# Rewriting the layer-1 linear attention of a two-layer gated block: weight centring, norms as scales, and an unrolled turn

## The diff under test

The row means of a projection are taken off by centring the rows of the weights and the dense bias once, at the start of the second stage; the squares of k, v and y are then summed on ScalarE, and q keeps its mean and variance on VectorE. Gamma and beta of v go into the per-head sums, those of k stay on VectorE, and the mask goes into the value scale. Keys and values have a PSUM bank each, the tiles of the current batch are read in place, the stream transposes read pairs of runs once, and the order of dense rows is permuted to fit. Finished rows are handled a turn later, and all turns are unrolled. What is removed is shown only in part.

```diff
...
     choose(1)
+    pool.wait_ge(c_w_in, 16 * C_LOADS)
+    for r in range(2):
+        ch.step(pool_.tensor_scalar(gated_rows[:, r, :], norm_rows[:, r, :], gates[:, 1:2], 1.0, ALU.mult,
+                                    ALU.mult))
+        for dt in range(ND):
+            ch.step(pool_.tensor_tensor(own_rows[:, r, dt, :], norm_rows[:, r, P * dt:P * dt + P],
+                                        head_block[:, :], ALU.mult))
+    ch.step(pool_.tensor_tensor(em_cols[:, :, 0], em[:, :], em[:, :], ALU.mult))
+    ch.step(pool_.tensor_copy(em_cols[:, :, 1], em[:, :]))
+    ch.wait()
+    pool.sem_inc(c_rows, 1)
...
+    def q_rstd(b):
+        need(pool, c_qss, b + 1)
+        ch.step(pool_.tensor_tensor(sq_q[:, 1, :], mv_q[:, :, 1], eps6[:, 0:NT], ALU.add))
+        ch.wait()
+        pool_.tensor_tensor(sq_q[:, 0, :], sq_q[:, 1, :], half[:, 0:NT], ALU.pow).then_inc(c_qr, 1)
+    def kv_rstd(b):
+        rstd(sq_kv[:, :, :, :], c_kvss, b + 1, None)
+        ch.wait()
+        need(pool, c_vm, b)
+        need(pool, c_sum_ps, b)
+        at = slice(NT * b, NT * b + NT)
+        pool_.tensor_tensor(v_scale[:, :], sq_kv[:, 0, :, 1], em_cols[:, at, 0], ALU.mult)
+        pool_.tensor_copy(v_ones[:, :, :, P:], em_cols[:, at, :].unsqueeze(2).broadcast_to([P, NT, ND, 2]))\
+            .then_inc(c_kvr, 1)
...
     def add_beta(b):
...
+        need(pool, n_h, B + b + 1)
+        xt = x_all[:, NT * b:NT * b + NT, :]
+        ch.step(pool_.tensor_tensor(xt, xt, gated_rows[:, 1:2, :].broadcast_to([P, NT, D]), ALU.add))
...
+        ch.wait()
+        xt = x_all[:, NT * b:NT * b + NT, :]
         pool_.tensor_tensor(xt, xt, y_c[:, :, :], ALU.add).then_inc(c_x, 1)
...
     copy_v(0)
     add_bias(0)
+    dve.wait_ge(c_w_in, 16 * C_LOADS)
+    rows8 = late[:, :].rearrange("p (r n) -> p r n", n=D)
+    ch.step(dve_.tensor_reduce(mean_c[:, 0:8], rows8, AX, ALU.add))
+    ch.step(dve_.tensor_reduce(mean_c[:, 8:9], norm_rows[:, 2, :], AX, ALU.add))
+    ch.wait()
+    ch.step(dve_.tensor_scalar(mean_c[:, :], mean_c[:, :], -1.0 / D, None, ALU.mult))
+    ch.wait()
+    dve_.tensor_scalar(norm_rows[:, 2, :], norm_rows[:, 2, :], mean_c[:, 8:9], None, ALU.add)
+    dve_.tensor_tensor(rows8, rows8, across(mean_c[:, 0:8], D), ALU.add).then_inc(c_ready, 1)
     for b in range(B):
         maximum(b, 0)
         maximum(b, 1)
...
+    token_norm(B - 1, 2 * B - 1)
+    def q_stats(b):
         need(dve, c_q_ps, b + 1)
...
+        for t in range(NT):
+            ch.step(dve_.bn_stats(stat_q[:, t, :], banks[1][:, D * t:D * t + D]))
+        ch.wait()
+        for t in range(NT):
+            last = dve_.bn_aggr(mv_q[:, t, :], stat_q[:, t, :])
+        last.then_inc(c_qss, 1)
...
+    def keys(b):
+        need(dve, c_kvr, b + 1)
+        need(dve, c_sum_ps, b)
+        for t in range(NT):
+            ch.step(dve_.scalar_tensor_tensor(t_c[:, t, :], banks[2][:, D * t:D * t + D], sq_kv[:, 0, t, 0:1],
+                                              norm_rows[:, 0, :], ALU.mult, ALU.mult))
+        ch.wait()
+        ch.step(dve_.tensor_tensor(t_c[:, :, :], t_c[:, :, :],
+                                   norm_rows[:, 1:2, :].broadcast_to([P, NT, D]), ALU.add))
+        ch.wait()
+        dve_.tensor_scalar(kp_c[:, :, :], t_c[:, :, :], 0.0, 1e-6, ALU.max, ALU.add).then_inc(c_kp, 1)
...
-            at = S * dt + P
-            dve_.tensor_tensor(kv_own[:, dt, :], banks[5][:, S * dt:at], head_block[:, :], ALU.mult)
-            last = dve_.tensor_tensor(k_own[:, dt, :], banks[5][:, at:at + 1].broadcast_to([P, P]),
-                                      head_block[:, :], ALU.mult)
+            ch.step(dve_.tensor_tensor(kv_own[:, dt, 0:P], banks[0][:, S * dt:S * dt + P],
+                                       own_rows[:, 0, dt, :], ALU.mult))
+            ch.step(dve_.tensor_scalar(k_own[:, dt, :], head_block[:, :],
+                                       banks[0][:, S * dt + P + 1:S * dt + P + 2], None, ALU.mult))
+        ch.wait()
+        for dt in range(ND):
+            last = dve_.scalar_tensor_tensor(kv_own[:, dt, 0:P], own_rows[:, 1, dt, :],
+                                             banks[0][:, S * dt + P:S * dt + P + 1], kv_own[:, dt, 0:P],
+                                             ALU.mult, ALU.add)
...
-                runs = banks[bank][:, S * dt:S * dt + S].rearrange("p (r n) -> p n r", n=DC).unsqueeze(2)
-                to = turned_c[:, i, DC * dt:DC * dt + DC, :].rearrange("p n (a r) -> p n a r", a=2)
-                ch.step(dve_.transpose(to, runs.broadcast_to([P, DC, 2, DC])))
-                if i and dt == 0:
-                    ch.step(dve_.tensor_scalar(den_c[:, 0, :], turned_c[:, 0, :, 0], parity[:, 0:1], 1e-6,
-                                               ALU.mult, ALU.add))
+                runs = banks[bank][:, S * dt:S * dt + S].rearrange("p (r q c) -> p q c r", q=HP_C, c=2)
+                ch.step(dve_.transpose(turned_c[:, i, dt, :, :].rearrange("p q (c r) -> p q c r", c=2), runs))
             ch.wait()
-        ch.step(dve_.scalar_tensor_tensor(den_c[:, 0, :], turned_c[:, 0, :, DC], parity[:, 1:2],
-                                          den_c[:, 0, :], ALU.mult, ALU.add))
+            if i == 0:
+                dens = turned_c[:, 0, :, :, :].rearrange("p a q (h e) -> p (a q) h e", e=DC)[:, :, :, 0]
+                ch.step(dve_.tensor_scalar(den_c[:, 0, :, :, :].rearrange("p a q h -> p (a q) h"), dens, 1e-6,
+                                           None, ALU.add))
+                ch.wait()
+                ch.step(dve_.reciprocal(den_c[:, 1, :, :, :].rearrange("p a q h -> p (a q h)"),
+                                        den_c[:, 0, :, :, :].rearrange("p a q h -> p (a q h)")))
...
-        att = att_c[:, :, :].rearrange("p k (n e) -> p (k n) e", e=DC)
-        turned = turned_c[:, 1, :, :]
-        ch.step(dve_.tensor_scalar(att, turned[:, :, 0:DC], parity[:, 0:1], None, ALU.mult))
-        ch.wait()
-        ch.step(dve_.reciprocal(den_c[:, 1, :], den_c[:, 0, :]))
-        ch.step(dve_.scalar_tensor_tensor(att, turned[:, :, DC:], parity[:, 1:2], att, ALU.mult, ALU.add))
-        ch.wait()
-        dve_.tensor_tensor(att, att, across(den_c[:, 1, :], DC), ALU.mult).then_inc(c_att, 1)
...
+        for dt in range(ND):
+            last = dve_.tensor_tensor(att_c[:, dt, :, :].rearrange("p h (q e) -> p q h e", e=DC),
+                                      turned_c[:, 1, dt, :, :].rearrange("p q (h e) -> p q h e", e=DC),
+                                      den_c[:, 1, dt, :, :].unsqueeze(3).broadcast_to([P, HP_C, 2, DC]),
+                                      ALU.mult)
+        last.then_inc(c_att, 1)
...
+    def out_bias(b):
...
+        dve_.tensor_tensor(y_c[:, :, :], banks[5][:, :].rearrange("p (t n) -> p t n", n=D),
+                           norm_rows[:, 2:3, :].broadcast_to([P, NT, D]), ALU.add).then_inc(c_yb, 1)
...
+        need(dve, c_yr, b + 1)
+        for t in range(NT):
+            last = dve_.scalar_tensor_tensor(y_c[:, t, :], y_c[:, t, :], sq_y[:, 0, t:t + 1],
+                                             gated_rows[:, 0, :], ALU.mult, ALU.mult)
+        last.then_inc(c_yg, 1)
...
+    for i in range(-2, B + 2):
+        if 0 <= i - 1 < B:
+            out_bias(i - 1)
+        if 0 <= i + 1 < B:
+            keys(i + 1)
+            queries(i + 1)
+        if 0 <= i < B:
             divide(i)
...
+        if i + 2 < B:
+            q_stats(i + 2)
+        if 0 <= i + 1 < B:
             own_sums(i + 1)
...
+        if 0 <= i - 1 < B:
+            out_norm(i - 1)
+        if 0 <= i - 2:
+            row_norm(i - 2)
+        if 0 <= i - 1 < B:
+            row_stats(i - 1)
...
     def copy_ctxT(b):
         need(act, c_cT_ps, b + 1)
+        need(act, c_kv_ps, b)
         act_.activation(ctxT[:, :, :], banks[0][:, :].rearrange("p (k n) -> p k n", n=S), ACT.Copy)\
             .then_inc(c_cT, 1)
...
+    def kv_squares(b):
+        need(act, c_kv_ps, b + 1)
         need(act, c_kp, b)
...
+        need(act, c_kvr, b)
         for t in range(NT):
             for w in range(2):
...
+                last = act_.activation(junk_act[:, 2 * t + w, :], banks[2 + w][:, D * t:D * t + D], ACT.Square,
+                                       accum_out=sq_kv[:, 0, t, w:w + 1])
+        last.then_inc(c_kvss, 1)
...
+    def masked_values(b):
+        need(act, c_kvr, b + 1)
+        need(act, c_sum_ps, b)
+        for t in range(NT):
+            last = act_.activation(v_ones[:, t, :, 0:P], banks[3][:, D * t:D * t + D].rearrange("p (a n) -> p a n", n=P),
+                                   ACT.Copy, scale=v_scale[:, t:t + 1])
+        last.then_inc(c_vm, 1)
...
+    def out_squares(b):
+        need(act, c_yb, b + 1)
+        need(act, c_yg, b)
+        for t in range(NT):
+            last = act_.activation(junk_act[:, 4 + t, :], y_c[:, t, :], ACT.Square, accum_out=sq_y[:, 0, t:t + 1])
+        last.then_inc(c_yss, 1)
...
+    pe.wait_ge(c_ready, 1)
+    def turn_ctx(b):
```

(150 more changed lines are left out.)

300 lines of the change are left out of this document (101 added, 199 removed).

## The computation

```python
def _L1_xattn_ref(q, k, v, mask, wq, wk, wv, ln_gamma, ln_beta, dense_w, dense_b):
    ...
    em = mask[:, None, :, None]
    qh = _split_heads(_layernorm(q @ wq, ln_gamma, ln_beta))
    kh = _split_heads(_layernorm(k @ wk, ln_gamma, ln_beta))
    vh = _split_heads(_layernorm(v @ wv, ln_gamma, ln_beta))
    q_prime = jax.nn.relu(qh) + EPS_K
    k_prime = (jax.nn.relu(kh) + EPS_K) * em
    vh = vh * em
    kv = jnp.einsum('bhnd,bhne->bhde', k_prime, vh)
    z = 1.0 / (jnp.einsum('bhnd,bhd->bhn', q_prime, k_prime.sum(axis=-2)) + EPS_K)
    att = jnp.einsum('bhnd,bhde,bhn->bhne', q_prime, kv, z)
    att = att.reshape(bsz, -1, D_MODEL)
    out = att @ dense_w + dense_b
    return _layernorm(out, ln_gamma, ln_beta)
...
x = x + jnp.tanh(g_xattn[1]) * _L1_xattn_ref(_layernorm(x, axis=-1), ctx_1024, ctx_1024, mask_BxS2_ff1, ...)
x = x + jnp.tanh(g_ffn[1]) * _L1_ffn_ref(_layernorm(x, axis=-1), L1_ffn_gate_w, L1_ffn_experts)
```

## Baseline

| | before |
|---|---|
| time, median of 3 runs | 864.0 us |
| profiled execution, own time | 865.05 us |
| its span | 863.2 us |
| TensorE busy | 716.6 us (83%) |
| VectorE busy | 508.1 us (59%) |
| ScalarE busy | 379.7 us (44%) |
| GpSimd busy | 373.3 us (43%) |
| mean granted TensorE clock | 0.907 |
| layer-1 attention, first transpose to first column sum | 580.3 to 771.5 us |

### Its profile

How to read it: one execution, slowest core, us unless ns; L and a number is a source line. 1 busy time by engine, 2 the same in 40 slices (tenths; PEclk the granted TensorE clock), 3 DMA queues, 4 the chain that set the end, 5 groups by cost and what they waited for, 6 DMA issues and landing times.

```text
span 863.2 us, 11245 instructions
## 1 busy us (share of the span) xinstructions
PE 716.6 (83%) x3468; PEld 461.2 (53%) x3468; DVE 508.1 (59%) x1388; ACT 379.7 (44%) x918; POOL 373.3 (43%) x499
## 2 busy tenths in 40 slices
PE   1989999999999999999837999975677787743598
PEld 1445655555555555555426677753455556632477
DVE  2456676666656666564522555542788788535942
ACT  1355556565655656555503455543344433100123
POOL 4454563655756365463524454522345554210000
PEclk9999999999999999999877999996988887555699
DMA  8600000000000000000001000300000000000002
GB/s 291 212 2 1 1 1 1 0 1 1 2 1 2 1 1 1 1 0 1 2 1 49 1 2 1 99 1 0 1 0 1 0 0 1 0 0 0 1 0 98
DMA packets 17797, 16.73 MB, mean 19 GB/s; under 512 B 4049, under 2 KB 16849, under 8 KB 17745
## 3 DMA queue, kind: packets, MB, share of 16 engines
q1 hardware_dynamic: 16736, 15.55, 5.7%
q10 hardware_dynamic: 1008, 0.53, 0.2%
HBM read 13.99 MB, written 2.10 MB: 19 GB/s over the span
## 4 chain that ended last, share of the span: by engine, by line
PE 67%; DVE 10%; issue 9%; POOL 8%; ACT 5%; DMA 1%; POOLq 1%; SPq 0%; DVEq 0%; ACTq 0%
PE bank L1718 16%; PE bank L1765 7%; PE bank L1773 6%; PE bank L1788 5%; PE bank L1797 3%; PE bank L931 3%; PE bank L1754 2%; PE bank L976 2%; PE bank L1173 2%; PE bank L963 2%; PE bank L953 2%; PE bank L985 2%; PE bank L1208 2%; PE bank L1182 2%; PE bank L940 2%
## 5 line engine op out<-in xcount | busy, mean ns | idle before, releaser
L1323 POOL TENSOR_SCALAR attn<-attn,recip_a 128x512 f32<-128x512 f32 x128 | 88.6, 704 | 114.1 <-DVE recip_a L1467 114.1
L1623 ACT ACTIVATE attn<-attn,negmax 128x512 f32<-128x512 f32 x128 | 91.4, 715 | 85.0 <-DVE negmax L1461 85.0
L1718 PE MATMUL bank<-arena 128*128 128x512 f32 x256 | 123.6, 613 | 2.6 <-ACT arena L1577 2.6
L1317 POOL TENSOR_TENSOR rnorm<-sumsq,half 128x8 f32<-128x8 f32 x48 | 79.0, 1646 | 47.2 <-DVE sumsq L1443 47.0
L1461 DVE CUSTOM_DVE_ANT_0 attn<-bank,mask_row 128x512 f32<-128x512 f32 x128 | 83.2, 687 | 21.3 <-PE bank L1765 18.9
L1718 PEld LDWEIGHTS bank<-arena 128*128 128x128 f32 x256 | 46.0, 194 | 58.0 <-issue 53.1
L1765 PE MATMUL bank<-arena 64*128 64x512 f32 x256 | 73.2, 649 | 2.0 <-ACT arena L1594 1.9
L1773 PE MATMUL bank<-ident,attn 128*128 128x128 f32 x512 | 68.4, 276 | 4.9 <-DVE probsT L1473 2.5
L1773 PEld LDWEIGHTS bank<-ident,attn 128*128 128x128 f32 x512 | 58.7, 142 | 23.5 <-POOL attn L1323 14.0
L340 POOL TENSOR_TENSOR arena<-arena,recip_b 128x512 f32<-128x512 f32 x32 | 33.2, 1051 | 53.3 <-DVE recip_b L470 53.3
L1473 DVE COPY late<-bank 128x512 f32<-128x512 f32 x32 | 22.0, 688 | 48.1 <-PE bank L1773 27.5
(11 more groups left out here) (213 smaller groups left out, 1591.1 us busy)
## 6 DMA issues: line engine op xcount, KB each, us to landing
head_tab<-in_head_weights SPq DMA_DIRECT2D x1, 3072.0 KB
c_all<-in_ctx SPq DMA_DIRECT2D x4, 512.0 KB, 9.9
x_all<-in_x SPq DMA_DIRECT2D x4, 512.0 KB, 10.3
head_tab<-in_L_ffn_experts SPq DMA_DIRECT2D x1, 2048.0 KB, 8.4
out<-x_all SPq DMA_DIRECT2D x8, 256.0 KB, 2.1
arena<-in_L_xattn_Wkv SPq DMA_DIRECT2D x2, 512.0 KB, 9.4
h_all<-in_L_xattn_Wq SPq DMA_DIRECT2D x1, 512.0 KB, 8.9
h_all<-in_L_xattn_Wo SPq DMA_DIRECT2D x1, 512.0 KB, 13.1
```

Source lines behind the costliest of these rows:

```text
L1317: pool_.tensor_tensor(rnorm[:, i, :], sumsq[:, i, :], half[:, 0:HA], ALU.pow).then_inc(a_rn, 1)
L1323: pool_.tensor_scalar(pr, pr, recip_a[:, n, side:side + 1], 1.0, ALU.mult, ALU.mult)\
L1623: act_.activation(pr, pr, ACT.Exp, bias=negmax[:, n, side:side + 1], scale=-1.0, accum_out=rowsum[:, n, side:side + 1]).then_inc(a_ex, 1)
L1718: last = pe_.matmul(banks[bank][:, :], xT_a[:, k, P * t:P * t + P], w[:, k, :], start=k == 0, stop=k == ND - 1)
```

## A guess before measuring

The prediction took VectorE to bound the old turn and TensorE the new one, at 15.3 us. Savings of 23 (turns), 14 (prologue) and 6 (epilogue), less 5 for centring, make 38 us off: 826 us, range 810 to 843.

## Measured

Faster: a run takes 5.0% less time than it did.

The kernel with the change takes 820.35 us (median of four runs, 819.82 to 822.02) beside 863.45 us for the kernel before in the same session: a ratio of 0.9498, 95% interval 0.947 to 0.9526, or 43 us off. The profiled execution's span went from 863.2 to 818.5 us.

A forecast was written before the change was run, and what follows sets the result against it.

The forecast's parts named there:

- VectorE comes first in the old turn: Steady turn of 18.6 us before the change: VectorE busy 15.1, TensorE 14.3, with VectorE waiting on GpSimd between passes.
- TensorE becomes the limit at 14.3 us, and the turn is 15.3: Steady turns after the change: TensorE's columns stay and bound the turn; seven turns of 15.3 us save 23.
- the microsecond that was added for the loop: Each new turn: about 1 us on top of TensorE's time, for divide, transposes, copy and output projection.
- VectorE falls to 9.6 us a turn: VectorE per turn, from 15.1 us: transposes -1.4, gamma -1.4, statistics -1.5, parity -1.1, mask -0.6, small operations +0.5.
- The terms that were given without a row: VectorE savings per turn: four half-width statistics over k and v 1.5 us by estimate, parity passes 1.1, mask 0.6.
- The 0.5 us of small operations: VectorE in each turn: the change adds about 0.5 us of small operations.
- Prologue -14: Before the first numerators: keys and values skip waiting for last layer-0 rows, tile copies go; 31.9 to about 18 us.
- Epilogue -6: After the last numerators, to the first column sum: shorter divide and one pass less, 28.8 to 23 us.
- Centring at the start +5: Before layer-0 attention's first maximum: VectorE centres 2048 weight columns, about 6 us, some 5 of it delaying TensorE.
- Clock falls to one half throughout: Strongest way to slower: TensorE's granted clock drops from 0.84, 24 us per turn, about 890 us; slower given 0.03.
- The sum: Whole kernel: turns 23, prologue 14 and epilogue 6 saved, less 5 for centring, gives 38 us off.

## Looking back

### Why the prediction was right, and where its steps were wrong

**The cause of the 43 us.** Most of it (31 us of 45 between the two spans) is the pipeline turn, 18.6 us on average before and 14.2 after. It comes from less VectorE work together with another order of the turn; neither did it alone, and both give 25 of the 41 us that lie between the kernel before with its loops unrolled and the new one. Edits on the kernel before, with its loops unrolled (861.3 us), give the table. The work left out is the statistics of keys and values, half the width of the stream transposes and the two passes for odd parity; the head sums are TensorE's products of keys with values, the numerators, once a turn, those of queries with head sums.

| in the kernel before, unrolled | all VectorE work | some left out, 3.2 us busy per turn |
|---|---|---|
| old order | 861.3 | 850.0 |
| statistics of finished rows behind the division | 860.8 | not run |
| head sums ahead of the output projection | 872.4 | 847.3 |
| both | not run | 836.6 |

By the waits in these traces three things held the old turn, each just behind the other: VectorE's 15 us of passes; TensorE's program, where head sums waited behind the output projection and the statistics of y; and the division, which waited behind GpSimd's residual. The change loosens all three. On top of less work, moving the head sums gave 2.7 us and then moving the statistics of finished rows 10.7. Less work with only the statistics moved wasn't run, so whether the head sums had to move is open.

The 16 us between 836.6 and 820.4 lie 10 in the seven turns (15.6 against 14.2 us on average) and 3 each ahead of the first and behind the last numerators, by the starts of the numerators. At least two causes can have made the turns' part, and no run tells them apart. GpSimd's beta pass over keys and values, which the change removes, held up a VectorE pass by 1.6 us a turn. And VectorE still had more passes there: with such delays taken off, some 12.2 us a turn against 10.2 in the new kernel, where ScalarE sums the squares of y. This part is argued and not shown.

From the other side, 4.2 us of VectorE work per turn put back into the new kernel took it to 866.1 us, the whole gain.

**VectorE comes first in the old turn: right, but not alone.** The prediction read 15.1 busy us of 18.6 and let the next engine's busy time be the next limit. With 3.2 us of that busy time left out and nothing else (850.0 us), the seven turns of the unrolled kernel fell only from 18.2 to 17.4 us on average. Busy sums of two engines don't show waits that become limits once the first engine is relieved.

**TensorE becomes the limit at 14.3 us, and the turn is 15.3: the step that failed.** The turn came out 14.2 us (13.7 to 14.0 in the steady ones), worth 31 us and not 23. No run shows the microsecond that was added for the loop. The 14.3 us were busy time at a clock of 0.84; the same columns take 11.7 us at the new kernel's 0.96. And TensorE's busy time isn't the limit: it is idle for 1.9 us of a turn of 13.7, and with half of the key and value projection left out the kernel took 822.7 us, no less than with it (though at a lower clock). The turn is a loop: VectorE from the division to the norm of finished rows (7.5 us, 662.48 to 669.98 in the trace), then TensorE with their transposes, the output projection and the next numerators (4.6 us), then ScalarE's relu and a VectorE pass. Moving the norm of finished rows ahead of the norm of y, which takes work out of this loop and nothing out of TensorE, gave 814.0 us. A steady turn got only 0.3 to 0.5 us shorter by it, as a wait for GpSimd's scales of keys and values lay just behind, and 3.2 of the 6.3 us came from one turn of 16.0 us, in which TensorE had partly run at a clock of 0.50 (its output projection took 2.84 us there).

**VectorE falls to 9.6 us a turn: 10.7 measured.** One microsecond of the difference is the norm of finished rows, two passes of 0.88 us each instead of 0.41, beside GpSimd's residual. Behind this lie two misses that cancel. The sum dropped the whole pass with gamma over keys and values (-1.4), but the keys keep theirs and take the addition of beta over from GpSimd (1.6 us a turn by their two groups). And it left out that the statistics of y go to ScalarE and its scale and gamma become one step (2.4 us a turn before, 0.9 after). The terms that were given without a row are in the trace of before, 634.5 to 691.9 us, per turn: statistics of keys and values 1.4 us (L527), the parity passes 1.1 (L590, L593), the mask 0.6 (L554). The 0.5 us of small operations was the author's estimate; no run shows it.

**Prologue -14: the amount is right** (43.3 to 29.1 us from the same copy late in layer-0 attention to the first numerators), the cause in part: the first keys and values are projected 7.5 us behind that copy instead of 13.6, ahead of the last rows, as forecast, but less VectorE work in the old order already took 4.7 of the 14 us. How the rest divides was not run. (The whole stretch before the first numerators was given as 31.9 us; the two lines it comes from stand 32.05 apart.) **Epilogue -6: nearly** (-4.5; the granted clock there is 0.50 before, from 742.71 to 771.53 us, and 0.66 after, from 702.48 to 726.80). **Centring at the start +5: right** (two passes of 2.2 us each and small ones; everything behind comes 5.2 us later; over all kernels run, that copy lies at 567.4 to 569.0 us without the centring and at 572.0 to 574.7 with it). The passes had been priced at 2.7 and 2.8 us, four times a pass of 512 columns.

**Clock falls to one half throughout: it did not, though both kernels have stretches at one half.** The granted clock of the kernel before by slice, in tenths, from its page (the three slices at 5 are 733.7 to 798.5 us):

```profile
PEclk9999999999999999999877999996988887555699
```

In its steady turns it was 0.50 from 664 to 666 us and 1.00 from 667 to 677, and from 743 to 771 us it was 0.50 throughout; the eight products of the numerators took 1.91 us at 612.35, at a clock of 1.00, and 3.77 at 742.71, at 0.50. In the turns of the kernel after it was 0.50 from 643 to 645 us and 1.00 from 646 to 692. TensorE waits shorter there (idle 1.9 us of a turn of 13.7, before 4.4 of 19.2), and the granted clock of three turns rose from 0.85 to 0.96. With VectorE work put back TensorE idled 6.5 us a turn at a clock of 0.83, the output projection took 3.41 us at 0.50 instead of 1.73 at 1.00, a factor of 1.97, and the turn grew by 6.6 us for 4.2 of work.

**The sum**: 38 us forecast, 44.8 found between the spans. The turns gave 8 us more than priced, the epilogue 1.5 less. That the time came inside the range is in part luck: the turn of 15.3 us was reached from a limit that doesn't hold, and VectorE's 9.6 us through misses that cancel.

### What to carry to other kernels

In a software pipeline over several engines, follow the chain through one whole turn and list every wait that would come next, before pricing a lighter engine; on the old kernel less work alone saved 11 us, two moves of order alone saved 0.4 and cost 11, and the three together saved 25. Take busy time of TensorE at its granted clock, not as a fixed cost: here it was 14.8 us a turn at 0.85 with 4.4 us idle, 11.7 at 0.96 with 1.9 idle, and 13.7 at 0.83 with 6.5 idle once VectorE work was put back. When two engines' passes over SBUF come to lie beside each other after a reordering, look at the mean of each again: one here went from 0.69 to 2.33 us.

### What the runs showed of the hardware

Some VectorE passes took longer beside one of GpSimd. In the new kernel, timeline of one turn:

```profile
667.50 0.88 DVE L604 SCALAR_TENSOR_TENSOR arena<-arena,sq_y,gated_rows 128x256 f32<-128x256 f32 x2
...
668.30 1.68 DVE L617 TENSOR_SCALAR h_all<-x_all,mv_n,rstd_n 128x256 f32<-128x256 f32 x2
...
668.46 1.36 POOL L407 TENSOR_TENSOR x_all<-x_all,arena 128x512 f32<-128x512 f32 x1 [1.25 <-DVE arena L604]
...
669.90 0.74 DVE L1372 BATCH_NORM_STATS2 stat_n<-x_all 128x6 f32<-128x256 f32 x2
```

Two norms of finished rows (L617) take 1.68 us together while GpSimd's addition of 1.36 us runs, and 0.73 at 721.30 us of the same trace, where GpSimd is idle. The second of them ends 0.16 us after that addition. The statistics at 669.90, beside GpSimd's next addition, take their usual 0.74. In the run with both edits of order, a product of two SBUF tensors took 2.33 us beside a GpSimd addition of 2.54; it took 0.69 before the call was moved. Why some passes take longer and others don't was not shown.

With TensorE work taken away its clock came out lower: with half of the key and value projection left out, 1.7 us per turn, the granted clock of whole executions was 0.917 to 0.929 against 0.933 to 0.940, and nothing was gained. Over three turns it was 0.82 against 0.96, in the longest of the six executions, with TensorE idle for 4.0 us of a turn of 16.1 against 1.9 of 13.7.

A square with an accumulator on ScalarE is two instructions in the profile of the new kernel, 0.41 us and 0.23 us for the reading (128 x 256, means of L790 from 642 to 683.3 us). They overlap: such squares start 0.36 us apart (668.45, 668.80 and 669.16 in the new kernel). The scale and bias pass that they replace takes 0.56 us (L844 of the kernel before, 634.5 to 691.9 us), and 12 of them kept ScalarE busy for 5.8 us, 0.48 each.
